# First tile of an aggregation stage: matrix built in two column halves, rows normalised on two engines, a reordered count and extra products

## The chip, the cores and the metric

One Trainium2 core. The metric is device microseconds of one execution; the kernel before took 722.44 us (median of 3 runs, 721.43 to 723.67). The engines are PE (TensorE), DVE (VectorE), ACT (ScalarE), POOL (GpSimd) and SP (SyncE, which only issues transfers here). Each runs its own list of instructions in order and waits for the others on semaphores.

## The reference

x is 2048 x 256, adj is 2048 x 2048, float32, about 0.8% of it nonzero. Four residual steps follow one another; the change touches the first alone:

```python
def _L0_gnn_ref(cur, incidence_m):          # cur = layernorm(x), incidence_m = adj
    head = (incidence_m > 0)
    head = head / max(sqrt(sum(head * head, axis=-1)), EPS)
    inc = incidence_m + head
    edge_fea = inc @ cur
    edge_degree = sum(inc, axis=-1)
    return edge_fea / edge_degree
x = x + _L0_gnn_ref(_layernorm(x), adj)
x = x + moe_64_experts_top2(_layernorm(x)) + shared_ffn
x = x + two_adjacency_attention(_layernorm(x), adj)
x = x + moe_8_experts_top2(_layernorm(x))
```

## The kernel before, in words

A tile is 128 rows of adj, held transposed in SBUF as 128 x 2048 (16 blocks of 128 columns, one per 128 rows of cur); there are NT = 16 tiles. For each tile the stage does this. ACT makes the 0/1 mask in bf16 with Sign and Relu (`mask_adj`, L581 and L583). PE adds the mask up with a matrix of ones, 16 products of 128x128 in bf16 (`count`, L1290). ACT takes the root of it (`sqrt_count`, L575, tile `nrm`). DVE builds inc in two passes over 2048 columns (`heads`: L828 multiplies adj with max(nrm, 1), L833 adds the mask, both into `inc_buf`, which has two halves for alternate tiles). PE multiplies the 16 blocks of inc with the 16 blocks of normalised rows (`rowsP`, 256 columns and a column of ones that gives the degree). A float32 product of 128 x 257 shows as two matrix instructions and two weight loads. DVE divides and adds to x (`finish_rows`), then normalises the row block for the routing of step two; PE transposes it (L1320) and makes the routing scores (`logits`, L1330); DVE finds the two best experts (`choose`, L871 and L873); POOL turns them into counts (`pick`, L443 to L450); PE ranks them (`rank`, L1344 and L1346); and POOL scatters the rows with indirect transfers into a buffer in DRAM that has to be zeroed before (`place_rows`, L461).

The order is written out by hand, and each engine's list is fixed. Around the change it is so. DVE takes the statistics of the 16 row blocks (L816, L819), the reciprocal of the roots (L907), `heads` of tile 0, the 16 normalisations (L809) and `heads` of tile 1. ACT makes mask 0, the root of count 0, the roots of the variances (L569), mask 1, the root of count 1, mask 2, and goes on with a loop whose first step makes mask 3 and then the root of count 2. PE makes count 0, a product with zeros, then `first_product` (L1299): it waits for inc 0 (semaphore inc_ready) and before block j for normalisation j (semaphore ln0_done); count 1 stands between block 7 and block 8. After it come count 2, eight small products with constants (L1314) and the aggregation of tile 1 (`aggregate`, L1304). In tile t's step PE does the transposes of tile t-2, 8 blocks, count t+2, scores of t-2, rank t-3, 8 blocks.

SP has issued tiles 0 to 3 of adj, x and 12 small constants at the start. After each inc_ready, in the order of the tiles, it loads the tile of adj four ahead into the buffer that came free (L282), and after the first four it issues also two transfers each that zero the DRAM buffer (`zero_rows`, L301, 771 KB each, 8 in all). `place_rows` of tile 0 waits for all 8.

Of the kernel before, what the change touches and what calls it, by code (L numbers as in the profile page):

```python
# [16 lines left out]
P = 128  # L17
N = 2048
D = 256
NT = N // P  # L20
# [21 lines left out]
ALU, ACT = mybir.AluOpType, mybir.ActivationFunctionType  # L42
# [3 lines left out]
class Chain:  # L46
# [5 lines left out]
    def link(self, ins):  # L52
        self.n += 1
        ins.then_inc(self.sem, 1)
        self.eng.wait_ge(self.sem, self.base + self.n)
# [58 lines left out]
def build(nc, x, adjb, gate, sw13, sw2, moe0, wgnn, wsaT, acol, wab, bab, bgcn, wg1, w1, w2, b1, b2, gamma, beta, out):  # L114
    ctx = ExitStack()
    with ctx:
        def sb(name, shape, dt=F32):
            return ctx.enter_context(nc.sbuf_tensor(name, shape, dt))

        def sem(name):  # L120
            return ctx.enter_context(nc.semaphore(name))

        def dram(name, shape, dt=F32):
# [9 lines left out]
        xs = sb("xs", [P, NT, D])  # L133
        rowsP = sb("rowsP", [P, NT, DA])
# [3 lines left out]
        inc_buf = sb("inc_buf", [P, 2, N])  # L138
# [14 lines left out]
        adj4 = [adj_buf[:, 0, :], adj_buf[:, 1, :], w1_rows[:, 0:N], w1_rows[:, N:2 * N]]  # L153
# [26 lines left out]
        ones_b = sb("ones_b", [P, P], BF16)  # L180
# [10 lines left out]
        mvl = sb("mvl", [P, U, 2])  # L191
        rsl = sb("rsl", [P, 2])
        mv = sb("mv", [P, NT, 2])
        rstd = sb("rstd", [P, NT])
        nrm = sb("nrm", [P, 2, P])
        rden = sb("rden", [P, 2])
# [44 lines left out]
        bank = [ctx.enter_context(nc.psum_tensor(f"bank{i}", [P, 512], F32)) for i in range(6)]  # L241
# [1 line left out]
        bank += [banks67[:, 0:512], banks67[:, 512:1024]]  # L243


        names = """b2_in b2_cut_ready b2_stored b2_rows_zero b2_rows_in sign_ready ln0_done y_scaled y_stats_done
            zeros_ready x0_zeroed const_in consts mask_ready count_done nrm_ready head_ready inc_ready prod_done x1_done vector_link pool_link
            stats_ready rstd_ready ln_ready tr_done xts_ready proj_done gnn_in tiles_ready tiles_spread
            et_in x1_zeroed xT_ready totals0_read ov_link row1_ready max_ready pick_ready rank_done slot_ready counts_done over_ready
# [5 lines left out]
        s = {n: sem(n) for n in names}  # L255
# [9 lines left out]
        y_out = [sem(f"y_out{i}") for i in range(V)]  # L265
        back_in = [sem(f"back_in{i}") for i in range(V)]
        back_used = sem("back_used")
        PAST = 16 * (E0 // V)

        late = [bank[6], bank[7], bank[2], bank[3]]  # L270
# [292 lines left out]
        def _(act):  # L563
# [7 lines left out]
            def sqrt_count(t, half, reused):  # L571
                act.wait_ge(s["count_done"], t + 1)
                if reused:
                    wait(act, s["head_ready"], t - 1)
                act.activation(nrm[:, half, :], bank[half][:, 0:P], ACT.Sqrt).then_inc(s["nrm_ready"], 1)  # L575
# [48 lines left out]
            sqrt_count(0, 0, False)  # L624
            sqrt_var(1)
            mask_adj(1, 0, 1)
            sqrt_count(1, 1, False)
            mask_adj(2, 0, 2)
            sweep(act, aggregation_step, 0, 4, 12, NT, 4)

# [170 lines left out]
        def _(dve):  # L801
            own = Chain(dve, s["vector_link"])
            link = own.link
# [19 lines left out]
            def heads(t, u, reused):  # L823
                half = u % 2
                dve.wait_ge(s["nrm_ready"], t + 1)
                if reused:
                    wait(dve, s["prod_done"], t - 1)
                dve.scalar_tensor_tensor(out=inc_buf[:, half, :].rearrange("p (t i) -> p t i", i=P),  # L828
                                         in0=nrm[:, half, :].unsqueeze(1).to_broadcast([P, NT, P]), scalar=1.0,
                                         in1=adj4[u].rearrange("p (t i) -> p t i", i=P),  # L830
                                         op0=ALU.max, op1=ALU.mult).then_inc(s["head_ready"], 1)
                dve.wait_ge(s["head_ready"], t + 1)
                dve.scalar_tensor_tensor(out=inc_buf[:, half, :], in0=adj4[u], scalar=0.0, in1=inc_buf[:, half, :],  # L833
                                         op0=ALU.is_gt, op1=ALU.add).then_inc(s["inc_ready"], 1)
# [62 lines left out]
            def cut_b2():  # L897
# [5 lines left out]
                link(dve.tensor_tensor(b2_rest[:, :], b2_rest[:, :], b2_cut[:, 1, :], ALU.subtract))  # L903
                dve.tensor_copy(b2_cut[:, 2, :], b2_rest[:, :]).then_inc(s["b2_cut_ready"], 1)

            dve.wait_ge(s["rstd_ready"], 1)
            link(dve.reciprocal(rstd[:, :], rstd[:, :]))  # L907
            heads(0, 0, False)
            for t in range(NT):
                normalise(rowsP[:, t, 0:D], t).then_inc(s["ln0_done"], 1)  # L910
            heads(1, 1, False)

# [354 lines left out]
            for r in range(NT // 2):  # L1267
                dve.wait_ge(back_in[r], 16 * (NT // V) + 16 * TOPK)
                for k in range(TOPK):
                    for j in range(2):  # L1270
                        t = 2 * r + j
# [9 lines left out]
        def _(pe):  # L1281
            pe.wait_ge(s["consts"], 1)

            def count(t, half, reused):

                pe.wait_ge(s["mask_ready"], t + 1)
                if reused:
                    pe.wait_ge(s["nrm_ready"], t - 1)
                for j in range(NT):
                    last = pe.matmul(bank[half][:, 0:P], ones_b[:, :], mask[:, half, j * P:(j + 1) * P], start=(j == 0), stop=(j == NT - 1))  # L1290
                last.then_inc(s["count_done"], 1)

            def first_product():
                pe.wait_ge(s["inc_ready"], 1)
                for j in range(NT):
                    if j == NT // 2:
                        count(1, 1, False)
                    pe.wait_ge(s["ln0_done"], j + 1)
                    last = pe.matmul(bank[2][:, 0:D + 1], inc_buf[:, 0, j * P:(j + 1) * P], rowsP[:, j, 0:D + 1], start=(j == 0), stop=(j == NT - 1))  # L1299
                last.then_inc(s["prod_done"], 1)  # L1300

# [4 lines left out]

            count(0, 0, False)
            pe.matmul(bank[7][:, 0:E0], ones_b[:, :], zero_b[:, :], start=True, stop=True)
            first_product()
            count(2, 0, True)  # L1310
            pe.wait_ge(s["const_in"], 16 * CONSTS)
# [357 lines left out]
```

## Time and profile before

| what | value |
|---|---|
| median of 3 runs | 722.44 us (721.43 to 723.67) |
| the profiled execution's own time | 722.1 us |
| its span | 720.3 us |
| PE busy | 643.8 us, 89% |
| PE weight loads | 565.4 us, 78% |
| DVE busy | 488.3 us, 68% |
| ACT busy | 330.2 us, 46% |
| POOL busy | 319.7 us, 44% |
| mean granted TensorE clock | 0.964 |
| stage of the change | first 32 us of the span; the aggregation as a whole ends at about 165 us |

Times in the rows are microseconds from the start of the span. PE is busy for 89% of the whole, but nearly idle in the first 20 us, which is a twentieth of the page's slices and where the change lies.

### The profile page before, as it was taken

How to read it: one execution, taken by the hardware profiler on the slowest of the kernel's cores; microseconds unless marked ns; L12 is line 12 of the kernel's file. 1: busy time of each engine (PE TensorE's matmuls, PEld its weight loads, DVE VectorE, ACT ScalarE, POOL GpSimd, SP SyncE). 2: the span in 40 equal slices, each digit the busy share in tenths (PEclk: the TensorE clock that was granted, in tenths of full speed). 3: DMA queues.
4: the chain of work that ended last, by engine and by line, in shares of the span. 5: the costliest groups of instructions: out<-in, count | busy, mean ns of one | idle time of the engine just before them, and what ended most of it. 6: DMA issues, size and time to landing. Idle time of an engine off the chain costs nothing.

```text
span 720.3 us, 14965 instructions
## 1 busy us (share of the span) xinstructions
PE 643.8 (89%) x3911; PEld 565.4 (78%) x3912; DVE 488.3 (68%) x1314; ACT 330.2 (46%) x692; POOL 319.7 (44%) x456
## 2 busy tenths in 40 slices
PE   1899999999999999979999999999999964999930
PEld 0788888888899999858888888888888853899920
DVE  5688888876555555478498767786778542566747
ACT  5466566412333333258534434344434342888820
POOL 2005888875365666500001343555445332455640
PEclk9999999999999999989999999999999985999985
DMA  9999878982599999380452221232212032344228
GB/s 340 293 294 314 288 261 278 395 337 72 174 336 306 298 306 304 109 290 31 137 213 66 111 89 73 74 116 97 80 73 73 30 145 87 95 131 123 90 78 305
DMA packets 61017, 131.61 MB, mean 183 GB/s; under 512 B 9283, under 2 KB 39255, under 8 KB 54566
## 3 DMA queue, kind: packets, MB, share of 16 engines
q1 hardware_dynamic: 48694, 107.88, 45.0%
q0 software_dynamic: 8016, 16.83, 6.5%
q10 hardware_dynamic: 4256, 6.29, 2.5%
q8 instruction: 22, 0.36, 0.2%
q14 instruction: 29, 0.24, 0.1%
HBM read 88.76 MB, written 45.22 MB: 186 GB/s over the span
## 4 chain that ended last, share of the span: by engine, by line
PE 68%; DVE 11%; issue 7%; POOL 7%; DMA 3%; ACT 2%; SPq 2%; POOLq 0%; DVEq 0%; ACTq 0%
PE bank L1539 14%; PE bank L1534 13%; PE bank L1436 8%; PE bank L1304 8%; PE bank L1455 4%; POOL pairs_dram L547 3%; PE bank L1588 3%; PE bank L1430 2%; PE bank L1505 2%; PE bank L1507 2%; PE banks L1370 2%; DVE inc_buf L828 2%; PE bank L1370 1%; POOL pick_k L447 1%; PE bank L1320 1%
## 5 line engine op out<-in xcount | busy, mean ns | idle before, releaser
L443 POOL COPY mx<-mxr 128x2 f32 (+1 forms) x27 | 27.4, 1014 | 223.9 <-DVE ixr L873 223.8
L1539 PE MATMUL bank<-rowsP,inc_buf 128*128 128x257 f32 x512 | 117.3, 382 | 0.0
L1534 PE MATMUL bank<-rowsQ,adj_buf 128*128 128x258 f32 x512 | 115.0, 382 | 0.0
L1304 PE MATMUL bank<-rowsP,inc_buf 128*128 128x257 f32 x480 | 110.6, 382 | 0.0
L1534 PEld LDWEIGHTS bank<-rowsQ,adj_buf 128*128 128x128 f32 x512 | 95.5, 189 | 14.0
L1539 PEld LDWEIGHTS bank<-rowsP,inc_buf 128*128 128x128 f32 x512 | 94.8, 189 | 12.8
L1304 PEld LDWEIGHTS bank<-rowsP,inc_buf 128*128 128x128 f32 x480 | 88.7, 190 | 11.6
L461 POOL DMA_INDIRECT x_dram<-xio,slot x64 | 67.0, 1047 | 39.4 <-DVE slot L883 21.3
L489 POOL DMA_INDIRECT pairs_dram<-slbc,idx_t x64 | 60.5, 946 | 43.0 <-DVE slbc L1003 28.9
L547 POOL DMA_INDIRECT pairs_dram<-adj_buf,idx_t x39 | 39.7, 1019 | 38.2 <-POOL idx_t L540 20.9
L650 ACT ACTIVATE xT_t<-bank 128x192 f32<-128x192 f32 (+1 forms) x103 | 35.4, 345 | 34.0 <-PE bank L1430 27.1
L720 ACT ACTIVATE negs<-negs 128x2048 f32<-128x2048 f32 x16 | 30.6, 1911 | 34.2 <-DVE negs L1157 34.2
L1430 PEld LDWEIGHTS bank<-ident,xio 96*128 96x128 f32 (+1 forms) x206 | 27.9, 144 | 20.1 <-issue 7.5
L994 DVE SCALAR_TENSOR_TENSOR av<-th,bank 128x96 f32<-128x96 f32 x64 | 16.2, 253 | 40.0 <-ACT th L656 40.0
L1430 PE MATMUL bank<-ident,xio 96*128 96x96 f32 (+1 forms) x206 | 36.7, 261 | 7.0 <-DMA xio<-x_dram 6.5
L1588 PE MATMUL bank<-xT_t,wm 128*128 128x128 f32 x312 | 42.5, 281 | 0.0
L595 ACT ACTIVATE xT_t<-bank 128x256 f32<-128x256 f32 x48 | 18.3, 382 | 52.5 <-PE bank L1320 52.5
L1588 PEld LDWEIGHTS bank<-xT_t,wm 128*128 128x128 f32 x312 | 39.2, 197 | 0.3 <-ACT xT_t L650 0.2
L1164 DVE SCALAR_TENSOR_TENSOR inc_buf<-adj_buf,negs 128x2048 f32<-128x2048 f32 x16 | 36.6, 2285 | 3.4 <-ACT negs L720 3.0
L1157 DVE SCALAR_TENSOR_TENSOR negs<-negs 128x2048 f32<-128x2048 f32 x16 | 36.7, 2292 | 0.5
L446 POOL TENSOR_SCALAR pick_k<-iota_e,ixe 128x8 f32<-128x8 f32 (+1 forms) x27 | 34.2, 1266 | 6.0 <-POOL ixe L444 6.0
L1155 DVE TENSOR_TENSOR negs<-slbc,rowsQ 128x2048 f32<-128x2048 f32 x16 | 36.5, 2281 | 0.1
(212 smaller groups left out, 1328.5 us busy)
## 6 DMA issues: line engine op xcount, KB each, us to landing
adj_buf<-in_adjb SPq DMA_DIRECT2D x24, 1024.0 KB, 5.1
x_dram<-rowsQ SPq DMA_DIRECT2D x16, 1028.0 KB, 12.4
wm<-in_moe SPq DMA_DIRECT2D x32, 384.0 KB
w_sb<-in_moe SPq DMA_DIRECT2D x32, 384.0 KB
w_sb<-in_adjb SPq DMA_DIRECT2D x8, 1024.0 KB, 7.5
x_dram<-rowsQ SPq DMA_DIRECT2D x8, 771.0 KB, 11.7
xio<-x_dram SPq DMA_DIRECT2D x64, 96.4 KB
xio<-x_dram SPq DMA_DIRECT2D x39, 128.5 KB
```

Source lines behind the costliest of these rows:

```text
L461: pool.indirect_dma_start(out=(x0_dram, x1_dram)[layer], out_offset=bass.IndirectOffsetOnAxis(ap=slot4[:, r, k:k + 1], axis=0), in_=xio[:, ...
L489: pool.indirect_dma_start(out=pairs[0], out_offset=bass.IndirectOffsetOnAxis(ap=idx_t[0:M0, v, 0:1], axis=0), in_=y8[0:M0, v, :], in_offse ...
L547: pool.indirect_dma_start(out=pairs[1], out_offset=bass.IndirectOffsetOnAxis(ap=idx_t[:, v, 0:1], axis=0), in_=y1_sb[:, v, :], in_offset=None,
L1155: link(dve.tensor_tensor(v(negs[:, :]), slbc[:, bass.ds(t * P, P)].unsqueeze(1).to_broadcast([P, NT, P]), rowsQ[:, :, DA + 3:DA + 4].to_br ...
L1157: dve.scalar_tensor_tensor(out=negs[:, :], in0=negs[:, :], scalar=0.01, in1=negs[:, :], op0=ALU.mult, op1=ALU.min).then_inc(s["exponents_r ...
L1164: dve.scalar_tensor_tensor(out=inc_buf[:, half, :], in0=adj_buf[:, half, :], scalar=0.0, in1=negs[:, :], op0=ALU.not_equal, op1=ALU.mult). ...
L1304: last = pe.matmul(bank[2 + half][:, 0:D + 1], inc_buf[:, half, j * P:(j + 1) * P], rowsP[:, j, 0:D + 1], start=(j == 0), stop=(j == NT - 1))
L1430: last = pe.transpose(bank[half][:, c * P:c * P + n], rows[0:n, c * P:(c + 1) * P], ident[0:n, 0:n])
L1436: last = pe.matmul(bank[2 + half][:, v * P:v * P + n], w[:, v * D + k * P:v * D + (k + 1) * P], xT_t[:, half, k, 0:n], start=(k == 0), sto ...
L1534: last = pe.matmul(bank[2 + half][:, 0:DA], adj_buf[:, half, j * P:(j + 1) * P], rowsQ[:, j, 0:DA], start=(j == 0), stop=(j == NT - 1))
L1539: last = pe.matmul(bank[half][:, 0:D + 1], inc_buf[:, half, j * P:(j + 1) * P], rowsP[:, j, 0:D + 1], start=(j == 0), stop=(j == NT - 1))
L1588: last = pe.matmul(bank[2 + half][:, c * P:(c + 1) * P], w1_t[:, half, k * H1 + c * P:k * H1 + (c + 1) * P], xT_t[:, half, k, :], start=(k ...
```

## The change

Tile 0 of the aggregation is treated otherwise; tiles 1 to 15 keep their code.

- DVE builds inc 0 in two column halves of 1024 (`first_head`, `first_inc`). The first half now stands ahead of the wait for the roots of the variances and signals a semaphore of its own (inc_half_ready); the second stands after the normalisation of row blocks 0 to 4 and signals inc_ready.
- Row blocks 5 to 11 (`BY_ACT`, seven) are normalised by ACT with one Identity activation each, scale = reciprocal of the root, bias = `nb0` = -mean times that, a new DVE instruction over 128 x 16. DVE keeps blocks 0 to 4 and 12 to 15. Two of the seven stand ahead of ACT's root of count 1, five behind it.
- In `first_product` count 1 stands between block 3 and block 4. The wait at the start is for the first half, that for the second stands before block 8.
- Between count 0 and the first product PE makes 56 products of 128x128 in bf16 of a constant with itself, into a bank that nothing reads.

```diff
+        BY_ACT = range(5, 12)
@@ ScalarE
             mask_adj(1, 0, 1)
-            sqrt_count(1, 1, False)
+            act.wait_ge(s["nb0_ready"], 1)
+            for t in BY_ACT:
+                if t == BY_ACT[2]:
+                    sqrt_count(1, 1, False)
+                act.activation(rowsP[:, t, 0:D], xs[:, t, :], ACT.Identity, scale=rstd[:, t:t + 1], bias=nb0[:, t:t + 1]).then_inc(s["ln0_act_done"], 1)
             mask_adj(2, 0, 2)
@@ VectorE
+            def first_head(h):
+                n = slice(h * N // 2, (h + 1) * N // 2)
+                v = lambda a: a[:, n].rearrange("p (t i) -> p t i", i=P)
+                dve.wait_ge(s["nrm_ready"], 1)
+                return dve.scalar_tensor_tensor(out=v(inc_buf[:, 0, :]), in0=nrm[:, 0, :].unsqueeze(1).to_broadcast([P, NT // 2, P]), scalar=1.0,
+                                                in1=v(adj4[0]), op0=ALU.max, op1=ALU.mult)
+            def first_inc(h):
+                n = slice(h * N // 2, (h + 1) * N // 2)
+                return dve.scalar_tensor_tensor(out=inc_buf[:, 0, n], in0=adj4[0][:, n], scalar=0.0, in1=inc_buf[:, 0, n], op0=ALU.is_gt, op1=ALU.add)
+            link(first_head(0))
+            first_inc(0).then_inc(s["inc_half_ready"], 1)
             dve.wait_ge(s["rstd_ready"], 1)
             link(dve.reciprocal(rstd[:, :], rstd[:, :]))
-            heads(0, 0, False)
-            for t in range(NT):
+            dve.scalar_tensor_tensor(out=nb0[:, :], in0=mv[:, :, 0], scalar=-1.0, in1=rstd[:, :], op0=ALU.mult, op1=ALU.mult).then_inc(s["nb0_ready"], 1)
+            for t in range(0, BY_ACT[0]):
+                normalise(rowsP[:, t, 0:D], t).then_inc(s["ln0_done"], 1)
+            first_head(1).then_inc(s["head_ready"], 1)
+            dve.wait_ge(s["head_ready"], 1)
+            first_inc(1).then_inc(s["inc_ready"], 1)
+            for t in range(BY_ACT[-1] + 1, NT):
                 normalise(rowsP[:, t, 0:D], t).then_inc(s["ln0_done"], 1)
             heads(1, 1, False)
@@ TensorE
             def first_product():
-                pe.wait_ge(s["inc_ready"], 1)
+                pe.wait_ge(s["inc_half_ready"], 1)
                 for j in range(NT):
+                    if j == NT // 4:
+                        count(1, 1, False)
                     if j == NT // 2:
-                        count(1, 1, False)
-                    pe.wait_ge(s["ln0_done"], j + 1)
+                        pe.wait_ge(s["inc_ready"], 1)
+                    if j in BY_ACT:
+                        pe.wait_ge(s["ln0_act_done"], j - BY_ACT[0] + 1)
+                    else:
+                        pe.wait_ge(s["ln0_done"], j + 1 if j < BY_ACT[0] else j + 1 - len(BY_ACT))
                     last = pe.matmul(...)
@@
             pe.matmul(bank[7][:, 0:E0], ones_b[:, :], zero_b[:, :], start=True, stop=True)
+            for j in range(56):
+                pe.matmul(bank[6][:, 0:P], ones_b[:, :], ones_b[:, :], start=True, stop=True)
             first_product()
```

## Rows read from the trace of the kernel before

**Rows 1.** Chain of waits, first 120 us: start, length, engine, tile, line.
```profile
20.25 6.61 PE bank L1299 x16
27.96 1.91 ACT mask L581
35.45 0.27 ACT nrm L575
```

**Rows 2.** Timeline of DVE: start, length, engine, line, operation, out<-in, idle time before.
```profile
13.34 1.17 DVE L819 BATCH_NORM_AGGREGATE mv<-st 128x2 f32<-128x6 f32 x16
14.88 0.25 DVE L907 RECIPROCAL rstd<-rstd 128x16 f32<-128x16 f32 x1 [0.37 <-ACT rstd L569]
15.16 2.29 DVE L828 SCALAR_TENSOR_TENSOR inc_buf<-nrm,adj_buf 128x2048 f32<-128x2048 f32 x1
17.49 2.29 DVE L833 SCALAR_TENSOR_TENSOR inc_buf<-adj_buf,inc_buf 128x2048 f32<-128x2048 f32 x1
19.70 5.25 DVE L809 TENSOR_SCALAR rowsP<-xs,mv,rstd 128x256 f32<-128x256 f32 x16
...
40.47 0.48 DVE L850 SCALAR_TENSOR_TENSOR xs<-bank,rden,xs 128x256 f32<-128x256 f32 x1
```

**Rows 3.** Timeline of PE, first 40 us.
```profile
9.80 1.87 PE L1290 MATMUL bank<-mask,ones_b 128*128 128x128 bf16 x16 [9.80 <-ACT mask L583]
11.46 0.26 PE L1308 MATMUL banks<-zero_b,ones_b 128*128 128x64 bf16 x1
20.25 6.61 PE L1299 MATMUL bank<-rowsP,inc_buf 128*128 128x257 f32 x16 [8.53 <-DVE rowsP L809]
26.69 1.05 PE L1290 MATMUL bank<-mask,ones_b 128*128 128x128 bf16 x16
27.59 3.69 PE L1299 MATMUL bank<-rowsP,inc_buf 128*128 128x257 f32 x16
31.86 1.07 PE L1290 MATMUL bank<-mask,ones_b 128*128 128x128 bf16 x16 [0.58 <-ACT mask L583]
33.63 3.72 PE L1304 MATMUL bank<-rowsP,inc_buf 128*128 128x257 f32 x16
```

**Rows 4.** Timeline of ACT, first 40 us.
```profile
11.71 0.28 ACT L575 ACTIVATE nrm<-bank 128x128 f32<-128x128 f32 x1 [0.75 <-PE bank L1290]
...
14.75 1.89 ACT L581 ACTIVATE mask<-adj_buf 128x2048 bf16<-128x2048 f32 x1
16.67 1.91 ACT L583 ACTIVATE mask<-mask 128x2048 bf16<-128x2048 bf16 x1
27.79 0.28 ACT L575 ACTIVATE nrm<-bank 128x128 f32<-128x128 f32 x1 [9.20 <-PE bank L1290]
```

**Rows 5.** PE instructions by line and shape, 22 to 24 us, then 27.5 to 31.5 us.
```profile
L1299 PE MATMUL bank<-rowsP,inc_buf 128*128 128x257 f32 x6 | 2.8, 635 | 0.0
...
L1299 PE MATMUL bank<-rowsP,inc_buf 128*128 128x257 f32 x16 | 3.7, 383 | 0.0
```

**Rows 6.** Windows: length, busy of PE, PEld, DVE, ACT, POOL, granted clock, DMA share, GB/s.
```profile
20.00:25.00 5.00, 4.75 (x11) 3.85 (x12) 4.95 (x16) 0.00 (x0) 0.00 (x0) 1.00 1.10 378
31.00:35.00 4.00, 3.42 (x32) 3.00 (x31) 1.71 (x1) 3.97 (x3) 0.00 (x0) 1.00 0.39 101
```

**Rows 7.** Timeline of ACT where Identity with two column operands occurs.
```profile
326.03 0.60 ACT L687 ACTIVATE xio<-xs,nbias,rstd 128x256 f32<-128x256 f32 x1
326.52 0.29 ACT L709 ACTIVATE rstd<-mv,eps_sb 128x1 f32<-128x1 f32 x1
```

**Rows 8.** Timeline of DVE, PE and POOL, 60 to 84 us.
```profile
64.87 1.30 POOL L461 DMA_INDIRECT x_dram<-xio,slot  x1 [1.93 <-DMA x_dram<-rowsQ]
...
67.96 0.19 POOL L443 COPY mx<-mxr 128x2 f32<-128x2 f32 x1 [0.33 <-DVE ixr L873]
...
69.50 2.29 DVE L828 SCALAR_TENSOR_TENSOR inc_buf<-nrm,w_sb 128x2048 f32<-128x2048 f32 x1
...
73.84 0.19 PE L1346 MATMUL banks<-cnt,tri_b 128*128 128x64 bf16 x1
...
80.31 2.33 POOL L447 TENSOR_SCALAR pick_k<-iota_e,ixe 128x64 f32<-128x64 f32 x1
...
83.10 0.20 PE L1346 MATMUL banks<-cnt,tri_b 128*128 128x64 bf16 x1 [0.43 <-POOL cnt L450]
```

More of the change, by code:

```diff
@@ L193, in build @@
         mv = sb("mv", [P, NT, 2])
+        nb0 = sb("nb0", [P, NT])
         rstd = sb("rstd", [P, NT])
@@ L243, in build @@
         bank += [banks67[:, 0:512], banks67[:, 512:1024]]
-        names = """b2_in b2_cut_ready b2_stored b2_rows_zero b2_rows_in sign_ready ln0_done y_scaled y_stats_done
+        names = """b2_in b2_cut_ready b2_stored b2_rows_zero b2_rows_in sign_ready ln0_done y_scaled y_stats_done inc_half_ready nb0_ready ln0_act_done
             zeros_ready x0_zeroed const_in consts mask_ready count_done nrm_ready head_ready inc_ready prod_done x1_done vector_link pool_link
```

## The prediction

> **What bounds the kernel now.** I read the page first: PE is busy 89% of the span but not in the first 20 us, so the views to read are the chain of waits there and the timelines of the three engines that feed it. The chain runs through the first eight blocks of the first product, then through ACT's mask 2 and the root of count 2 [rows 1]. It goes to ACT because count 1 stands behind those eight blocks: its root starts at 27.79, and ACT, done with mask 1 at 16.67 + 1.91 = 18.58, has idled 9.20 us for it [rows 4]. The first product itself waits on DVE: statistics to 14.51, reciprocal, 4.6 us of inc 0, the first normalisation at 19.70, PE 0.55 later [rows 2, 3]. The reader is to see a second thing. The eight blocks before count 1 take 26.69 - 20.25 = 6.44 us, the eight behind it 31.28 - 27.59 = 3.69: one instruction lasts 635 ns at 22 to 24 us and 383 ns later [rows 5]. Count 0 likewise takes 11.46 - 9.80 = 1.66 us from its start to the next product's, count 1 takes 27.59 - 26.69 = 0.90 [rows 3]. Both are about a factor of two, the ratio of the clock's levels 1.2 and 2.4 GHz, and both follow idle PE. The granted clock prints 1.00 there [rows 6]; I believe the durations and not this column. The seven rows on ACT, the halves and the early count shorten one chain, the 56 products the other factor.
>
> **The change, step by step, in the profiled execution's times.** *DVE.* A half pass costs between 2.29 / 2 = 1.15 and, with 256 elements at 0.48 and the line through both, 0.48 + 768 x 1.01 ns = 1.26 [rows 2]; I take 1.23. nrm 0 has been there since 11.99 [rows 4], so the first half starts where the statistics end, 14.53: passes to 15.76 and 17.03. The root of the variances is hidden under it. Reciprocal 0.25 and nb0: no such 128x16 operation is in the trace; between nothing and the reciprocal's 0.28 with its hand-over (14.88 to 15.16), I take 0.17, near the upper row. First normalisation at 17.45, against 19.70. *PE* starts 0.55 later, at 18.0, against 20.25: 2.25 us from halving.
>
> *The 56 products.* They begin at 11.6. At count 0's rate, 1.66 / 16 = 0.104 us, they take 5.8 us and end at 17.4, at count 1's 0.90 / 16 = 0.056 they take 3.1 us and end at 14.7 [rows 3]. Both lie before 18.0, so their cost is nothing as long as DVE's 3.5 us of halves and reciprocal cover them; past that each costs 0.06 to 0.10. PE then has been active since 9.80, and idles 0.6 to 3.3 us before the first block. In before PE was slow from 20.25 through the eight blocks and fast at 26.69, having worked without a stop. Here it works without a stop from 9.80 on for at least as long as the 56 need, so I take the fast rate from block 0 on: 3.69 / 8 = 0.46 by the group, 0.44 where the next one follows.
>
> *PE, first product.* Blocks 0 to 3 from 18.0 to 19.75 (DVE delivers one each 0.33, faster than PE takes them), count 1 to 20.65 (mask 1 is there at 18.58). Its root starts 1.10 us after the count, as before (26.69 to 27.79): 20.85. Blocks 4 to 15 follow without a stop if their inputs are in time: 12 x 0.44 = 5.3, end 25.9, against 31.28. DVE: normalisations 0 to 4 to 19.1, second half 2.5 us to 21.6, blocks 12 to 15 to 22.9, inc 1 to 27.6 against 32.7. Block 8 is wanted at 22.4, so inc_ready at 21.6 is in time.
>
> *ACT.* This is the step that I think sets the size. Identity with two column operands lasts 0.60 and lets the next start after 0.49 [rows 7]. Mask 1 to 18.58, two rows to 19.6, wait for the root at 20.85 (0.17 to the next), five rows 2.45: mask 2 starts at 23.5 against 27.96. That is 4.5 us earlier. Block 9 is wanted on PE at 22.8 and ready at 22.8; blocks 10 and 11 are within 0.1 of it, so ACT's rows cost PE nothing or some tenths. Behind the seven rows mask 2 and mask 3 are queued, then the root of count 2; count 2, the constants' products and tile 1 wait for mask 2. Mask 2 arrives at 27.35, PE having idled 1.4; tile 1 starts at 29.1 against 33.63. So PE's gain of 5.4 is cut to 4.5 by ACT. If Identity were as dear as its full 0.60, the gain is 4.0; if it cost the 0.33 of DVE's normalisations (5.25 / 16), 5.3, and inc 1 then allows 5.1.
>
> *Transfers.* inc_ready 0 comes at 21.65 instead of 19.78, 1.9 later, and with it adj 4 and two zeroing transfers; the queues are full at that time (share 1.10) and adj 4 is not wanted before 31, so nothing. From inc_ready 1 on all issues are 4.5 to 5 earlier, but only the slack of 31 to 35 us can be used, 4.0 x (1 - 0.39) = 2.4 us [rows 6]; behind it the engines are full. The zeroing that POOL awaits ends at 64.87 [rows 8] and so comes at about 62.4, while all else has moved by 4.5. The bounds are 0 and 4.5 earlier: 64.9 and 60.4. I take 62.4, for the transfers have the same bytes to move.
>
> *What this costs.* From 64.87 POOL takes 67.96 - 64.87 = 3.1 us to its next pick (0.33 of it waiting), so it is there at 65.2, and DVE's two passes, at 69.50 in before, now run 65.0 to 69.6. In before POOL's short operations last 2.33 when they meet such a pass [rows 8]. Two do so here, and the count is ready at about 69.95. PE wants it at 73.84 - 4.5 = 69.35 and waits 0.6. In the next tile POOL stands to DVE as before, with its wait of 0.43. What is left is 4.5 - 0.6 = 3.9, and with the bounds of the zeroing 2.0 to 4.5.
>
> By the Trainium skill ("SBUF — State Buffer", the part on the shared port pair) GpSimd and VectorE arbitrate for one pair with an exclusive lock, and the loser is blocked for the whole instruction. By this rule POOL's tile is two DVE passes whatever the operation, and the sum would be the same 0.6.
>
> **Sum.** 722.1 - 4.0 = 718.1 for the profiled execution. It stands 0.34 below the median of 722.44, so the forecast is 718.4. Nothing behind 84 us differs in code, and the stages behind it wait on one another and not on a clock time, so the shift goes through to the end.
>
> **Rivals.** *A, the fast clock is lost again*, chance 0.14. For it: PE may idle up to 3.3 us between the last of the 56 and block 0, and before 20.25 it had idled 8.53 [rows 3]. Against it: a part of the 56 will be slow, which shortens the gap. Blocks 0 to 3 then last 4 x 0.80 = 3.2 and count 1 1.66: the root at 23.1, mask 2 at 25.7, gain 2.2 less 0.3, time 720.5. By the Trainium skill ("TensorE: Matmul & The Clock Gate", the section on the clock gate) a TensorE that has been idle drops to half its clock and must earn it back; no row here has a gap of this length to show where that begins.
>
> *B, POOL takes over*, chance 0.12, slower than before. POOL waits for DVE's scores only 0.3 to 0.5 us a tile [rows 8], so it has almost no slack in the 12 tiles that follow. If the late zeroing leaves it in a phase where its count always meets a DVE pass, PE waits the 0.43 of row 83.10 in each, or one more blocked operation, up to 0.6: 12 x 0.43 to 12 x 0.6 is 5.2 to 7.2, against a gain of 4.5. It decides from 0.38 us a tile; time 723.5 to 725. Against it: DVE waits for PE too and so slides back to the old phase.
>
> *C, the shift is swallowed further on*, chance 0.06: zeroing at 64.9 and the queue of adj behind it hold the stage; 720 to 722.5.
>
> *D, PE is the bound and all pieces reach the end*, chance 0.08: 5.1 us, no wait at POOL, 717.3 or a little under.
>
> **How the numbers follow.** The forecast, gains of 3.0 to 4.9, that is 717.5 to 719.4, has 0.60. Range 716.9 to 721.9: the forecast, D, A and most of C, with B left out and some of each tail. A change of 0.3%, 2.2 us, is about what can be told from none here. Faster by more than that is below 720.27: forecast, D and 0.06 of A, 0.74. Within: the rest of A, C and 0.04 of B, its milder end, 0.18. Slower, above 724.6: the rest of B, 0.08.
>
> **What would show it.** First normalisation at 17.4 to 17.5; block 0 near 18.0 with instructions of some 385 ns and not 635; root of count 1 near 20.9; mask 2 starting at 23.5; tile 1 at 29.1; the zeroing's end near 62.4 with POOL's wait for it risen from 1.93 to about 4; PE's wait for POOL about 0.6 at 69. If block 0 shows 635 ns, A holds; if PE waits for the count in each later tile, B. The forecast is wrong if the seven rows cost ACT over 0.6 each, or if the shift at tile 1 is larger than at 160 us by over 1.5.

## The result, and the profile after

The changed kernel takes 720.88 us (median of 15 runs, 718.32 to 722.62), the kernel before beside it 722.37 (15 runs, 720.61 to 724.19). The ratio is 0.9975 [0.9964, 0.9987]: 1.5 to 1.8 us faster, where 4.0 were forecast. The sign is right and the time lies in the range, but it is the size of rival C, which had 0.06. The profiled execution took 720.88 us, its span is 719.1 (before 720.3) at a mean granted clock of 0.959 (before 0.964).

I read the first 30 us first, since all the edited code runs there. Timeline of PE after the change (start, length, engine, line, operation, out<-in, idle time before and its releaser):

```profile
9.79 1.87 PE L1316 MATMUL bank<-mask,ones_b 128*128 128x128 bf16 x16 [9.79 <-ACT mask L585]
...
11.52 5.03 PE L1341 MATMUL banks<-ones_b 128*128 128x128 bf16 x56
17.51 1.97 PE L1330 MATMUL bank<-rowsP,inc_buf 128*128 128x257 f32 x8 [0.96 <-DVE rowsP L815]
19.32 1.05 PE L1316 MATMUL bank<-mask,ones_b 128*128 128x128 bf16 x16
20.22 5.43 PE L1330 MATMUL bank<-rowsP,inc_buf 128*128 128x257 f32 x24
26.95 1.07 PE L1316 MATMUL bank<-mask,ones_b 128*128 128x128 bf16 x16 [1.30 <-ACT mask L585]
27.85 1.00 PE L1347 MATMUL banks<-acol_sb,wsaT_sb 128*128 128x2 f32 x8
28.71 5.40 PE L1335 MATMUL bank<-rowsP,inc_buf 128*128 128x257 f32 x16
```

Tile 1 starts at 28.71 against 33.63 [rows 3], blocks 0 to 3 take 1.97 us, and the first product runs at the fast rate from its first block on (its last twelve blocks take 5.43). The feeding engines, DVE and then ACT:

```profile
14.22 1.19 DVE L917 SCALAR_TENSOR_TENSOR inc_buf<-nrm,adj_buf 128x1024 f32<-128x1024 f32 x1
15.45 1.22 DVE L923 SCALAR_TENSOR_TENSOR inc_buf<-adj_buf,inc_buf 128x1024 f32<-128x1024 f32 x1
...
16.87 0.17 DVE L929 SCALAR_TENSOR_TENSOR nb<-mv,rstd 128x16 f32<-128x16 f32 x1
16.96 1.70 DVE L815 TENSOR_SCALAR rowsP<-xs,mv,rstd 128x256 f32<-128x256 f32 x5
...
20.42 0.28 ACT L577 ACTIVATE nrm<-bank 128x128 f32<-128x128 f32 x1 [1.05 <-PE bank L1316]
20.59 2.56 ACT L633 ACTIVATE rowsP<-xs,nb,rstd 128x256 f32<-128x256 f32 x5
23.05 1.90 ACT L583 ACTIVATE mask<-w_sb 128x2048 bf16<-128x2048 f32 x1
```

The root of count 1 stands at 20.42 against 27.79 [rows 4], mask 2 at 23.05 against 27.96 [rows 1]. At tile 1 PE is 4.9 us earlier; behind it all three engines have moved by the same 4.5 us: the first transposes stand at 38.39 against 42.89, the first rank at 52.05 against 56.54. The gain is there at 52 us.

It is lost at the first scatter. Timeline of POOL, then of PE, after the change:

```profile
64.62 1.21 POOL L463 DMA_INDIRECT x_dram<-xio,slot  x1 [6.15 <-DMA x_dram<-rowsQ]
...
71.11 0.32 POOL L452 TENSOR_TENSOR cnt<-pick_k 128x64 bf16<-128x64 f32 x1
...
71.49 0.20 PE L1379 MATMUL banks<-cnt,tri_b 128*128 128x64 bf16 x1 [1.98 <-POOL cnt L452]
...
80.75 0.20 PE L1379 MATMUL banks<-cnt,tri_b 128*128 128x64 bf16 x1 [0.44 <-POOL cnt L452]
```

POOL is released by the zeroing at 64.62. In before it was 64.87 [rows 8]: everything POOL had won it spends waiting, 6.15 us in place of 1.93. PE then waits 1.98 for POOL's count, and the next rank stands at 80.75 against 83.10: 2.35 of 4.5 us are left. The chain of waits (first 120 us) says the same; one piece of it is new:

```profile
45.03 1.47 SPq L303
46.54 17.08 DMA x_dram<-rowsQ
...
66.13 2.02 POOL x_dram L463
68.15 1.54 POOL xio L437
```

The last zeroing transfer, issued at 46.5, is under way for 17.08 us. The first expert of the next stage starts at 182.15 against 184.42, so 2.27 us arrive there. The span is only 1.2 shorter. The code of the pieces that follow is the same in both kernels. From the first expert to the end of the wait near 605 us they took 420.5 us here and 421.0 before, and from there to the end 116.4 and 114.9. Over all kernels below this last part took 114.7 to 116.4 us, so one profile says little about 1 us at its end. Nor does it at 180 us: when the changed kernel ran again, its first expert started at 183.81. I compare positions and medians together.

Why did the zeroing end no earlier? First, its last transfers were not issued 4.5 us earlier. SP's rows, the load of adj 7 and the last two zeroing transfers, after and then before:

```profile
43.30 1.69 SPq L284 DMA_DIRECT2D w_sb<-in_adjb  x1
45.03 3.55 SPq L303 DMA_DIRECT2D x_dram<-rowsQ  x2
```

```profile
47.38 0.36 SPq L282 DMA_DIRECT2D w_sb<-in_adjb  x1
47.79 3.29 SPq L301 DMA_DIRECT2D x_dram<-rowsQ  x2
```

The load starts 4.1 us earlier but holds SP for 1.69 us in place of 0.36. The last transfer is issued at 46.5 against 49.5, 3.0 earlier, and lands 17.1 us later against 14.3: at 63.6 against 63.8. Second, the queues carried no more. Windows after (length, PE, PEld, DVE, ACT, POOL, granted clock, DMA share, GB/s):

```profile
31.00:35.00 4.00, 4.00 (x29) 3.41 (x28) 3.97 (x2) 3.51 (x2) 0.00 (x0) 0.84 1.05 293
20.00:66.00 46.00, 44.70 (x277) 38.66 (x275) 36.51 (x66) 31.07 (x41) 8.35 (x12) 0.96 1.07 296
```

and the kernel before over the same stretch:

```profile
20.00:66.00 46.00, 44.05 (x273) 37.92 (x274) 35.12 (x58) 27.35 (x32) 6.22 (x12) 1.00 0.98 298
```

The idle share of 31 to 35 us was filled as foreseen, 0.39 to 1.05 [rows 6]. But the whole stretch moved no more: 296 GB/s in place of 298, at a share of 1.07 in place of 0.98. Divided by the share, that is 298 / 0.98 = 304 GB/s before and 296 / 1.07 = 277 after. The transfers stood in a longer line (the eight zeroing transfers landed 15.3 us after issue, median, against 11.7), and the line as a whole ended when it had ended before.

### The profile page after: what moved, and what is told of

It is laid out like the page before. It is cut to its first block, busy times and chain, and to the rows that moved or that the text cites. A ratio compares the mean times of both kernels' runs of the same rounds, so it can differ in the third digit from the quotient of the medians.

```text
span 719.1 us, 15080 instructions
## 1 busy us (share of the span) xinstructions
PE 647.3 (90%) x3967; PEld 569.4 (79%) x3968; DVE 486.6 (68%) x1310; ACT 333.5 (46%) x699; POOL 319.5 (44%) x456
## 4 chain that ended last, share of the span: by engine, by line
PE 72%; DVE 8%; DMA 6%; POOL 4%; issue 4%; ACT 2%; SPq 2%; DVEq 0%; POOLq 0%; ACTq 0%
PE bank L1572 14%; PE bank L1567 13%; PE bank L1469 8%; PE bank L1335 7%; PE bank L1621 5%; PE bank L1488 4%; PE bank L1463 3%; DMA x_dram<-rowsQ 2%; PE bank L1632 2%; PE banks L1632 2%; PE bank L1538 2%; PE banks L1403 2%; PE bank L1540 2%; PE bank L1403 2%; POOL pick_k L449 1%
## 6 DMA issues: line engine op xcount, KB each, us to landing
x_dram<-rowsQ SPq DMA_DIRECT2D x8, 771.0 KB, 15.3
```

## The experiments

Two theories. *Backlog*: the zeroing's end decides how much of the 4.5 us passes POOL; a kernel that ends it earlier keeps more, one that ends it later loses that much. *Pace*: the 4.5 us cannot pass, because POOL, DVE and PE hold each other to a rhythm (rival B's kind), or the time after 84 us swallows them. All times beside the kernel before on the same chip: 722.97 (first four kernels), 723.86 (next four), 721.73 (next three), 723.72 (last four).

**The same kernel once more**, no edit.

> The changed kernel once more, as the measure for the other three. My theory: the local gain of some 4.5 us at tile 1 is real in each execution, and about 2.2 us of it are lost at 64 to 71 us, where POOL waits for the zeroing of the DRAM buffer that ends no earlier than before (64.6 against 64.9). So again zeroing near 64.6, POOL waiting 5.5 to 6.5 us, PE waiting near 2.0 for POOL's count, and 1.3 to 2.5 us gain in all. Rival: the late zeroing was an accident of one profiled execution; then the wait for it differs by more than 1.5 us here and the time may be anything from 718 to 721.

720.93 us, 0.9972 [0.9958, 0.9986]. POOL was released at 65.41 (wait 6.89), PE waited 2.84 at 72.44. The median repeats, and so does the place where the gain is lost; this profiled execution lost more there, and its first expert starts at 183.81, only 0.6 us earlier than in before.

**Wider pieces.** The zeroing writes rows of 1028 bytes. Here each piece is three rows, 3084 bytes, the same bytes in all. They are read from 32 partitions in place of 96, so the length of a piece is not all that differs:

```diff
 def zero_rows(b):
-    sp.dma_start(x0_tiled[8*b:8*b+8, 0:M0, :].rearrange("e r d -> r e d"),
-                 zeros[0:M0, 0:8*DX].rearrange("p (e d) -> p e d", e=8))
+    sp.dma_start(x0_tiled[8*b:8*b+8, 0:M0, :].rearrange("e (p r) d -> p e (r d)", r=3),
+                 zeros[0:M0//3, 0:3*DX].unsqueeze(1).to_broadcast([M0//3, 8, 3*DX]))
```

It was run in the changed kernel (e2, repeated in e5 and e12) and in the kernel before (e3, repeated in e6).

> The changed kernel, the eight zeroing transfers written in pieces of three rows (3084 bytes in place of 1028, a third of the packets, the same bytes). If the zeroing's end is what takes back the gain, it comes earlier (I expect 3 to 8 us, so before 61), POOL's wait of 6.15 shrinks to under 3, PE's wait of 1.98 for POOL's count goes to under 0.7, and the kernel gains another 1.3 to 2.2 us against the changed kernel: near 718.8. Rival, that POOL and DVE are in an unlucky phase of their own: the zeroing comes earlier and the time stays within 0.5 us of the changed kernel. Second rival, that bytes and not packets limit the transfers: the zeroing still ends near 64 and nothing changes.

> The kernel before with the same wider zeroing. POOL waited only 1.93 us there and PE not at all in that tile, so by my theory the zeroing moves by as much as in the changed kernel and the time by 0 to 0.5 us. By the rival that any relief of the transfers helps the whole stage, it gains as much as the changed kernel does from it (1.3 us or more).

> The changed kernel with the zeroing in pieces of three rows once more. Before this it gained 5.4 us over the kernel before, the wait for the zeroing down to 1.0. If that is the mechanism and no accident: zeroing ends at 58 to 61, no wait of PE for POOL near 70, 4.5 to 6 us less than the kernel before. If it was an accident of that job: within 1 us of the changed kernel (720.9).

> The kernel before with the same wider pieces once more. The first time the zeroing ended at 65.4, no earlier than with narrow ones, which the theory of packets does not explain. Expected by the theory of a shared queue (the zeroing's end is its last issue plus the backlog): last issue near 49.5 as before, end at 62 to 65.5, time within 1.3 us of the kernel before. By the theory that packets alone set it: end at 58 to 60.

> The changed kernel with the zeroing in pieces of three rows, the measure for e13 to e15 on this chip. 717.5 to 718.5; POOL waits at most 1.5 us for the zeroing.

| kernel | us | ratio to before | POOL released | its wait for the zeroing | first expert |
|---|---|---|---|---|---|
| changed, wide (e2) | 717.54 | 0.9928 [0.9906, 0.9950] | 59.42 | 1.00 | 179.99 |
| again (e5) | 718.45 | 0.9927 [0.9913, 0.9941] | 58.96 | none | 180.32 |
| again (e12) | 718.3 | 0.9926 [0.9900, 0.9953] | 60.11 | 1.62 | 181.09 |
| before, wide (e3) | 721.74 | 0.9989 [0.9972, 1.0007] | 65.42 | 2.97 | 183.93 |
| again (e6) | 721.77 | 0.9972 [0.9961, 0.9982] | 65.94 | 2.87 | 184.56 |

With wide pieces in the changed kernel POOL no longer waits for the zeroing, or by 1 to 1.6 us. Timeline of POOL in e5:

```profile
58.96 3.05 POOL L463 DMA_INDIRECT x_dram<-xio,slot  x1 [0.18 <-issue]
```

The first expert is 3.3 to 4.4 us earlier than in before, close to the whole local 4.5, and the time is 5.2 to 5.4 us down. The same edit is worth 0.8 to 2.0 us in the kernel before. In the changed kernel it takes off another 3.3 us (0.9928 against 0.9972 of e1, which ran beside it). So the pace of POOL, DVE and PE does let 3.3 to 4.4 us pass, and *Pace* is out. The page's rows of DMA issues, 20 to 66 us (out<-in, count, KB each, median us to landing), with the line of packets, of the changed kernel:

```profile
DMA packets 8539, 13.63 MB, mean 296 GB/s; under 512 B 1009, under 2 KB 7281, under 8 KB 7802
...
x_dram<-rowsQ SPq DMA_DIRECT2D x8, 771.0 KB, 15.3
adj_buf<-in_adjb SPq DMA_DIRECT2D x4, 1024.0 KB, 10.6
```

and of e5:

```profile
DMA packets 4594, 14.76 MB, mean 321 GB/s; under 512 B 1019, under 2 KB 1147, under 8 KB 3723
...
x_dram<-rowsQ SPq DMA_DIRECT2D x8, 771.0 KB, 11.6
adj_buf<-in_adjb SPq DMA_DIRECT2D x4, 1024.0 KB, 10.0
```

Half as many packets carry 8% more. The pairs of zeroing transfers landed at 34.7, 44.6, 54.3 and 63.6 us in the changed kernel and at 32.9, 42.2, 50.3 and 57.9 in e5. By the Trainium skill ("DMA: Bandwidth & Descriptors", on why small descriptors are slow) the inside of a DMA engine adds some three beats of 32 bytes to each packet. An estimate from this page would be 33 + 3 beats against 97 + 3 for three rows, 7% less; from the first pair to the last the landings took 28.9 and 25.0 us, 13% less, so here the direction agrees and the measured gain is larger.

In the kernel before the same pieces did not end the zeroing earlier: its last transfer landed at 64.4 in e3 and 65.0 in e6, against 63.8 with narrow ones. What divides the kernels with wide pieces is whether they hold the 56 products. In all seven that do (e2, e5, e12 and e10, e11, e13, e14 below) it landed between 57.9 and 60.4 us, in the three that do not (e3, e6, e9) between 63.5 and 65.0. How far the first tile is ahead does not divide them: tile 1 starts at 32.23 in e13, where the transfer landed at 60.4, and at 30.58 in e9, where it landed at 63.5. Why products on PE should matter to it, no run here shows.

**More ahead of the zeroing.** The opposite dose: two 1028 KB transfers that otherwise come much later are issued in front of the first one.

```diff
 sp.wait_ge(s["inc_ready"], t + 1)
+if c == 0:
+    zero_piece(NT // 2)
+    zero_piece(NT // 2 + 1)
 load_adj(t + 4, adj4[c % 4], adj4_in[c % 4])
...
-for b in range(NT // 2, NT):
+for b in range(NT // 2 + 2, NT):
     zero_piece(b)
```

> The changed kernel with two transfers of the other zeroing (1028 KB each, pieces of 8 KB, issued later otherwise) put ahead of the first adj load, so 2.1 MB more stand before the eight transfers that POOL waits for. At some 300 to 400 GB/s that is 5 to 7 us. If the zeroing's end is the backlog's end and sets the stage: POOL released at 69 to 72, its wait 11 to 13 us, time 4 to 7 us above the changed kernel. If the queues have slack: nothing.

726.36 us, 1.0033 [1.0020, 1.0046]. Its POOL:

```profile
70.76 1.34 POOL L466 DMA_INDIRECT x_dram<-xio,slot  x1 [14.05 <-DMA x_dram<-rowsQ]
```

Released 6.1 us later than in the changed kernel; the first expert is 5.4 later (187.57), and the time is up by 4.4 us by the ratios (1.0033 against 0.9972 of e1). But the edit holds back the loads of adj too, and that is not the zeroing. Two rows of PE and one of ACT in this kernel:

```profile
57.08 0.41 PE L1356 MATMUL bank<-ident,xio 128*128 128x128 f32 x2 [1.14 <-DVE xio L871]
67.76 0.41 PE L1356 MATMUL bank<-ident,xio 128*128 128x128 f32 x2 [1.84 <-DVE xio L871]
...
62.77 1.91 ACT L586 ACTIVATE mask<-w_sb 128x2048 bf16<-128x2048 f32 x1 [4.18 <-DMA w_sb<-in_adjb]
```

PE loses 3.0 us in these two waits, which the changed kernel does not have. The rank that waits for POOL stands at 76.17, 4.7 later, with a wait of 3.15 in place of 1.98. So of the 4.7 us there the longer wait for POOL is 1.2. With adj in time PE would have come earlier and waited longer, so this run does not show by itself what the end of the zeroing costs.

The whole set of profiles is the better evidence. Take the kernels with the changed first tile or most of it, e7 and e8 aside. In six of them (e2, e5, e10, e11, e12, e14) POOL starts its first scatter at 59.0 to 61.4, and the first expert starts at 179.0 to 181.1. In the five others it does so at 64.4 to 65.8, and the first expert starts at 182.2 to 185.0. *Backlog* stands: a late end of the zeroing takes back a gain that is there at 52 us.

**The same line in another order.** The zeroing issued ahead of the load of adj in each step.

```diff
 sp.wait_ge(s["inc_ready"], t + 1)
-load_adj(t + 4, ...)
 if c < 4:
     zero_rows(2 * c)
     zero_rows(2 * c + 1)
+load_adj(t + 4, ...)
```

> The changed kernel, in each of the first four steps the two zeroing transfers issued ahead of the adj load instead of behind it. The last adj load (1 MB, some 2.6 us at 400 GB/s) then no longer stands before the last zeroing. By the backlog theory POOL is released near 62 instead of 64.6 and the time is 1 to 2 us below the changed kernel, as the adj tiles, 2 to 5 us later, are still in time (adj 7 landed at 56.6, its mask starts at 57.0). Rival: adj tiles 5 to 7 come too late for ACT and the stage loses what POOL gains; time the same or up to 2 us more.

723.98 us, 1.0006 [0.9995, 1.0018]: the gain that I expected is missed. POOL is released at 63.68, 0.9 earlier, and ACT pays for it. One of four such rows of its timeline:

```profile
35.24 1.91 ACT L583 ACTIVATE mask<-adj_buf 128x2048 bf16<-128x2048 f32 x1 [4.34 <-DMA adj_buf<-in_adjb]
```

The four waits of ACT for adj are 3.2 to 4.3 us. In a full line the order only changed who came late: the zeroing's place is taken from adj, which ACT wants at once.

**Whether something behind competes.** The transfers that zero the second buffer, of which two are issued before 66 us, moved behind the stage (narrow pieces).

```diff
     zero_rows(2 * c + 1)
-else:
-    zero_piece(t - 4)
...
-for b in range(NT // 2, NT):
+for b in range(NT):
     zero_piece(b)
```

> The changed kernel with narrow pieces, the eight transfers that zero the second buffer (1028 KB each, the first issued at 53, behind the zeroing that POOL waits for) issued after the stage instead. If they compete with it from behind, the zeroing ends at 61 to 63 instead of 64.6 and the kernel gains 0.5 to 2 us. If each queue takes its transfers in the order of issue: the zeroing ends at 64 to 65 as before; the time then is within 0.5 us, unless the later adj loads or the later stage gain or lose by it.

723.57 us, 0.9998 [0.9981, 1.0016]. POOL released at 65.80 with a wait of 7.23, no earlier than in the changed kernel, and the last zeroing transfer lands 17.1 us after its issue, as there. So it is not the transfers behind the eight that delay them. The time is 1.9 us above the changed kernel's by the ratios. The first expert starts at 185.02 and waits 1.01 us for its rows (DMA named as releaser), where all other kernels show 0.56; where the rest of the loss lies is not shown.

**The 56 products**, left out with narrow pieces (e4) and with wide ones (e9), and added alone to the kernel before with wide pieces (e13).

```diff
-for j in range(56):
-    pe.matmul(bank[6][:, 0:P], ones_b[:, :], ones_b[:, :], start=True, stop=True)
```

> The changed kernel without the 56 constant products. Local theory: blocks 0 to 3 run at half rate, count 1 too, mask 2 starts near 25.7 instead of 23.05 and tile 1 is some 2.2 us later than in the changed kernel. If the zeroing alone decides what reaches the end, the time is nevertheless that of the changed kernel within 0.5 us, since POOL just waits some 2 us less at the same 64.6. If instead the local shift goes through, it is 2 us slower than the changed kernel, no gain against the kernel before.

> The changed kernel with the wider zeroing, without the 56 products. Now that the zeroing is out of the way, a later mask 2 (25.65 instead of 23.05 in the earlier run without them) should reach the end: 2.0 to 2.6 us more than the changed kernel with wider zeroing (ratio to the kernel before near 0.996 instead of 0.9927). Rival: the products are worth nothing either way; ratio 0.992 to 0.994.

> The kernel before with wider zeroing and the 56 products alone. They end by 17 and PE then idles some 3 to 4 us until 20.25; if the fast rate holds over that, count 1 starts at 23.8 instead of 26.7 and mask 2 near 25.1 instead of 28.0: 2.5 to 2.9 us less than the kernel before with wider zeroing, near 719. If the rate is lost in that gap: nothing gained. If the products themselves are what lets the zeroing end early: POOL released at 58 to 60 here too.

e4: 722.1 us, 0.9983 [0.9968, 0.9997]. PE in e4:

```profile
17.51 3.76 PE L1330 MATMUL bank<-rowsP,inc_buf 128*128 128x257 f32 x8 [5.79 <-DVE rowsP L815]
21.07 1.91 PE L1316 MATMUL bank<-mask,ones_b 128*128 128x128 bf16 x16
```

Block 0 starts at the same 17.51, and four blocks take 3.76 us in place of 1.97, the count 1.91 in place of 1.05; mask 2 comes at 25.65 and tile 1 at 31.31, both 2.6 later. That is near the cost of the lower clock as the prediction reckoned it under A (3.2, 1.66, mask 2 at 25.7). At the next stage little of it is left. POOL is released at 64.76 after a wait of 3.72 in place of 6.15, and the first expert starts at 183.14, between the changed kernel's two values (182.15 and 183.81). The time is 1.2 us longer (722.1 against 720.93 of e1), and the two intervals overlap. It is what *Backlog* asks for: 2.6 us more or less in front of the zeroing's end hardly count.

With wide pieces e9 took 720.98, 0.9993 [0.9980, 1.0006], 2.8 to 3.1 us behind the two kernels run beside it below (e10 and e11, which hold the products and lack another part each). Tile 1 starts there at 30.58, 1.9 later than in e2, and POOL is released at 64.42. So taking the products out costs about 3 us with wide pieces, and it costs it in two ways: the slower first tile, and a zeroing that ends 4 to 5 us later than with them, for which no run shows a reason.

e13, products alone: 722.05 us, 0.9965 [0.9946, 0.9983], hardly more than e6. POOL does not wait for the zeroing in it (61.72), and the first expert starts at 183.08, some 1.5 us earlier than in before and in e6. In it PE stands idle after them until inc 0 is whole. Its PE, and its windows:

```profile
11.52 4.09 PE L1310 MATMUL banks<-ones_b 128*128 128x128 bf16 x56
20.11 5.35 PE L1299 MATMUL bank<-rowsP,inc_buf 128*128 128x257 f32 x16 [4.51 <-DVE rowsP L809]
```

```profile
16.00:20.00 4.00, 0.00 (x0) 0.00 (x0) 3.97 (x4) 2.42 (x2) 0.00 (x0) 1.00 1.02 391
20.00:24.00 4.00, 3.89 (x11) 3.19 (x12) 4.00 (x13) 0.00 (x0) 0.00 (x0) 0.57 1.12 367
```

After 4.51 us of idleness the eight blocks run at a granted clock of 0.57 and take 5.35 us, against 6.61 in before [rows 3] and 3.71 in e11, which has the halves and idles 2.11 us. So without the halves close behind them the 56 products bring less than half of what they bring with them.

**ACT's rows and the early count**, taken back one at a time in the wide kernel: no rows on ACT (e10), count 1 behind block 8 with its root behind the seven rows (e11), three rows on ACT in place of seven (e14).

```diff
-BY_ACT = range(5, 12)      # e14
+BY_ACT = range(5, 8)
...
-if j == NT // 4:           # e11
+if j == NT // 2:
     count(1, 1, False)
```

> The changed kernel with the wider zeroing, all 16 row blocks normalised on DVE again (halves, early count and the 56 products kept). ACT then starts mask 2 right behind the root of count 1, near 20.7 instead of 23.05, but DVE has 7 x 0.33 = 2.3 us more before inc 1: inc 1 at 29.2 instead of 26.9, count 2 near 24.5 no longer last. Tile 1 of PE waits for inc 1 at 29.3 instead of mask 2's path at 28.7, and the root of count 2 comes earlier, so DVE is the chain: inc 2 follows at 29.2 + 4.6 = 33.8 instead of 35.4. By my theory that ACT sets the size in the changed kernel, this is 0 to 1.5 us faster than the changed kernel with wider zeroing. Rival, that the seven rows on ACT pay: it is 0.5 to 2 us slower.

> The changed kernel with the wider zeroing, count 1 back between block 7 and block 8, and its root behind ACT's seven rows. Count 1 ends near 22.1 instead of 20.2, while ACT's seven rows without the wait between them end at 18.3 + 7 x 0.49 = 21.8; the root at 22.2, mask 2 at 22.5 instead of 23.05. If ACT's list is the chain, the early count was worth nothing, and this is the same or 0.5 us faster than the changed kernel with wider zeroing. Rival: the early count carries part of the gain, 1 to 2 us slower.

> Wider zeroing and three row blocks on ACT (5 to 7) instead of seven; DVE takes 8 to 11 as well. Mask 2 starts near 21.2 instead of 23.05, inc 1 is ready at 28.2 instead of 26.9 and PE's tile 1 starts at 28.3 instead of 28.7, inc 2 near 33.6 instead of 35.4. If ACT's list is what sets the local size: 0.5 to 1.5 us less than e12. If the stage is held by POOL and the transfers anyway: equal to e12 within 0.4 us.

e14 took 718.18 us, 0.9927 [0.9905, 0.9950], beside 718.3 and 0.9926 of e12: three rows on ACT do as well as seven. e10 took 718.15 us, 0.9956 [0.9939, 0.9973]; e11 717.87, 0.9954 [0.9937, 0.9971]. Their times are those of the wide kernel with all parts (717.5 to 718.5), but the kernel before ran faster beside them (721.73), and their ratios are some 2 us worse than its 0.9926 to 0.9928. No such kernel ran beside them, so times and ratios leave open whether these two parts earn up to 2 us. The profiles speak against it: the first expert starts at 178.99 in e10 and 179.40 in e11, the earliest of all.

In e10 mask 2 starts at 20.87, 2.2 earlier, but PE has waited for its rows and tile 1 starts at 29.41, 0.7 later; the first transposes still stand 1.0 us earlier (37.41, in e12 38.44). In e11 mask 2 is at 22.48 and tile 1 at 28.14. e14 moves the transposes 2.0 us forward (36.39) and gains nothing. Its POOL and PE:

```profile
61.40 1.21 POOL L463 DMA_INDIRECT x_dram<-xio,slot  x1 [2.72 <-DVE slot L889]
62.91 3.06 POOL L463 DMA_INDIRECT x_dram<-xio,slot  x1 [0.30 <-issue]
...
69.30 0.20 PE L1379 MATMUL banks<-cnt,tri_b 128*128 128x64 bf16 x1 [1.75 <-POOL cnt L452]
```

PE waits 1.75 us for the count there, where e12 has no wait, and the first expert starts at 180.96 against 181.09: two more microseconds are lost at POOL. The profile names DVE as releaser, whose result stood at 60.57, but the last zeroing transfer landed only 0.2 us before that. It was issued 2.0 us earlier than in e12 (43.4 against 45.4) and landed 1.3 later (60.4 against 59.1). This is the first loss over again with wide pieces: issued earlier, it did not end earlier.

## Why the prediction was wrong

By its own steps, in the profiled execution:

- *DVE.* Halves 1.19 and 1.22 us (1.23 taken), nb0 0.17 (0.17), first normalisation at 16.96 (17.45). Right; the statistics had ended 0.2 earlier than in before.
- *The 56 products and the fast rate.* Hidden, 0.96 us of idle behind them, fast from block 0. Right. A did not come to pass there, and e4 measured its local price: mask 2 at 25.65 (25.7).
- *ACT.* Five rows 2.56 us (2.45), root at 20.42 (20.85), mask 2 at 23.05 (23.5), PE idle for it 1.30 (1.4), tile 1 at 28.71 (29.1). The local gain came out at 4.9 at tile 1 and 4.5 from the transposes on, as said. That ACT's list sets its size holds for the kernel as written: with fewer rows on ACT the transposes come 1.0 (e10) and 2.0 us (e14) earlier. e14 shows that four of its seven rows earn nothing at the end; for all seven and for the early count it stays open.
- *Transfers: the step that failed.* I let the zeroing end 2.4 us earlier, at 62.4, from 4.0 us at an idle share of 0.61. POOL was released 0.25 earlier, at 64.62. Two things were wrong. Not all issues came 4.5 to 5 us earlier: the last one came 3.0 earlier, at 46.5. And the idle share was used, but no byte was moved by it: I took a share of busy time for capacity. The same bytes, issued earlier into queues that were full already, cost more busy time (304 to 277 GB/s for a full share), and the last transfer took 2.8 us longer to land. My bounds, 60.4 and 64.9, did hold it; I took the middle where the row nearest to it, the share of 1.10 from 20 to 25 us [rows 6], and my own "behind it the engines are full" spoke for the late end.
- *What this costs.* With the zeroing at 64.9 I had the gain at 2.0; 2.35 were left after the next rank and 2.27 at the first expert. PE's wait was 1.98 and not 0.6. From the wrong input the working came out near, but not by its own path: the operations that met DVE's passes were the second scatter (2.02) and the copy behind it (1.54), not two of the picks.
- *The sign of being wrong.* I had named a shift at tile 1 that is larger than at 160 us by over 1.5. It came: 4.92 against 2.3.
- *Rivals.* C happened, in its place (the zeroing) and size (720 to 722.5), with 0.06; it should have had as much as the forecast. B, POOL taking over for good, is seen nowhere: the wait is 0.44 one tile on, as it was in before, and the wide kernels carry 3.3 to 4.4 us past the same twelve tiles.
- *The end.* The forecast let 4.0 us pass to the end unchanged. Of 2.3 us at 182, the medians show 1.5 to 1.8, within what the later stages vary by; in the repeat it was 0.6 us at the first expert and 2.0 by the medians.

What stays open: why full queues move narrow pieces at a lower rate when the line is longer, and why the wide edit brought the end of the zeroing forward only in kernels that hold the 56 products. e6 gained 2 us by its ratio with the zeroing no earlier than in before and the first expert at 184.56, and no row that I read explains it; e3, the same kernel, gained 0.8 with an interval that includes no gain.

The version that beats both is the changed kernel with wide pieces: 717.5 to 718.5 us, 0.9926 to 0.9928 of before in three separate comparisons.

## What to carry to other kernels

When compute moves forward, ask first of each transfer that the next stage awaits whether it stands in a full line: here it then ended when it had ended before, and the gain stopped there. An idle stretch of the DMA share was no reserve of bytes; compare the GB/s of the whole stretch as well, and price "no earlier" as the first case. What helped here was the transfer itself, written in fewer and longer pieces, and not its order; that it helped in one kernel and not in the other says to measure it in both.

## What the hardware showed beside this

- The granted clock lags or fails to show: it prints 1.00 over blocks that run at half the rate before the first rise [rows 5, 6], but records a later fall (0.57 over 20 to 24 us in e13, behind the idleness). One such fall came in the changed kernel after 0.96 and 1.30 us of idleness. The window of 29 to 33 us:

```profile
29.00:33.00 4.00, 4.00 (x12) 3.18 (x12) 2.17 (x1) 3.97 (x4) 0.00 (x0) 0.59 1.14 160
```

  In it tile 1's first half took 5.40 us. In e1, the same kernel after the same 1.30, it took 3.72:

```profile
28.79 3.72 PE L1335 MATMUL bank<-rowsP,inc_buf 128*128 128x257 f32 x16
```

  The end was the same in both, for tile 1 has slack to DVE. By the Trainium skill ("TensorE: Matmul & The Clock Gate", the section on the clock gate) an idle TensorE falls to half its clock; here the fast rate was lost after 4.51 us of idleness in e13. It was kept over 0.96 us before block 0 in the changed kernel and over 2.12 us in e2, where the first four blocks took 1.98 us. After a wait of 1.30 it was lost in the changed kernel and kept in e1, e2, e5 and e12.
- POOL's indirect transfers last 1.0 to 1.3 us alone and up to 3.06 when a pass of DVE runs beside them (58.96 in e5, 62.91 in e14), as its small operations do [rows 8]. In the changed kernel the second one took 2.02 us beside DVE's pass at 65.03, which is part of the 1.98 us above.
- Identity with two column operands costs 2.56 / 5 = 0.51 us a row back to back, close to the 0.49 between two starts in [rows 7].
